# Adjacency-masked attention over 32 graphs: cycles of two heads, and transposes done by DMA

### What does this kernel compute?

```python
# layer 0: h = layernorm(x) * gamma + beta; q, k, v = split(h @ w_qkv.T), 8 heads of 64
scores = einsum('bihd,bjhd->bhij', q, k) * 64 ** -0.5
scores = where((adj | eye)[:, None], scores, -1e9)
x = layernorm(x + (softmax(scores) @ v) @ w_out.T + b_out)
# layer 1: the same with q, k, v = x @ Wq, x @ Wk, x @ Wv, 4 heads of 64, mask adj (no eye)
x = layernorm(x + attention(x, adj) @ Wo + bo)
```

### What does the change do?

The unit of work becomes a pair of heads. A score product reads 64 rows of the unstacked queries and keys, three products a head, with the two heads' products (rows 0 to 63 and 64 to 127) in turn; the stacking DMAs go. There are four score banks, and one bank each for transposed probabilities and values. Of a pair, the even head's probabilities are still transposed on TensorE; the odd head's are split into high and low parts first and both are transposed by one DMA (256 KB of float16). Inputs and attention outputs, too, are split first, their low parts on GpSimd, and transposed by DMA. Values of a pair are taken two cycles after its scores. The diff is cut to its core.

```diff
 LAYER0 = Layer(0, 8, 0,
-               [(0, QK, 0, 1), (1, QK, 1, 1), (2, QK, 2, 1), (3, QK, 3, 1), (3, ATTN_T, 0, -1),
-                (4, V, 0, 1), (4, ATTN_T, 1, -1), (5, INPUT_T, 0, 2), (5, OUT_BEGIN, 0, -1),
-                (6, OUT, 0, -1), (7, V, 1, 1)])
+               [(0, V, 1, 0), (1, OUT_BEGIN, 0, -2), (2, OUT, 0, -2), (3, QK, 0, 1), (4, QK, 1, 1), (5, QK, 2, 1),
+                (6, QK, 3, 1), (7, V, 0, 1)])
 LAYER1 = Layer(1, 4, 8 * GRAPHS,
-               [(0, QK, 0, 2), (1, V, 0, 1), (1, INPUT_T, 0, 3), (2, ATTN_T, 0, -1), (2, QK, 1, 2),
-                (3, OUT, 0, -1)])
+               [(0, QK, 0, 1), (1, QK, 1, 1), (2, V, 0, 1), (3, OUT, 0, -2)])
 LAYERS = (LAYER0, LAYER1)
-TRANSITION = {GRAPHS - 1: [(0, QK, 0, 1), (1, QK, 1, 1), (2, INPUT_T, 0, 2), (3, ATTN_T, 0, -1),
-                           (3, ATTN_T, 1, -1), (4, V, 0, 1), (5, OUT, 0, -1), (6, QK, 0, 2), (7, QK, 1, 2),
-                           (7, INPUT_T, 0, 3)],
-              GRAPHS: [(0, QK, 0, 2), (1, V, 0, 1), (1, INPUT_T, 0, 3), (2, ATTN_T, 0, -1), (2, ATTN_T, 1, -1),
-                       (2, QK, 1, 2), (3, OUT, 0, -1)]}
+TRANSITION = {GRAPHS - 1: [(0, V, 1, 0), (1, OUT_BEGIN, 0, -2), (2, OUT, 0, -2), (3, QK, 0, 1), (4, QK, 1, 1),
+                           (7, V, 0, 1)]}
...
-        score_ps = [psum(f"score_ps{b}") for b in range(2)]
-        probT_ps = [psum(f"probT_ps{b}") for b in range(2)]
-        value_ps = [psum(f"value_ps{b}") for b in range(2)]
+        score_ps = [[psum(f"score_ps{turn}{b}") for b in range(2)] for turn in range(2)]
+        probT_ps, value_ps = psum("probT_ps"), psum("value_ps")
...
+            def transpose_odd(g, p):
+                if not g.live:
+                    return
+                turn = p % 2
+                sp.wait_ge(odd_lo_done[turn], g.pair_turn(p) + 1)
+                sp.sem_inc(sp_passed, 1)
+                if due(g.pair(p) - 1):
+                    sp.wait_ge(values_done, g.pair(p) - 1)
+                    sp.sem_inc(sp_passed, 1)
+                sp.dma_start_transpose(oddT[turn][:, :, :, :, :].rearrange("p s q k n -> p (s q k) n"),
+                                       prob_split[turn][:, :, :, :].rearrange("p s q n -> p (s q n)")).then_inc(
+                                           odd_loaded[turn], DMA)
...
+            def split_attention(g, half):
+                if not g.live:
+                    return
+                b = g.half_buffer(half)
+                pool.wait_ge(attn_hi_done, g.halves(half) + 1)
+                nc.gpsimd.tensor_tensor(attn_split[b][:, :, 1, :], attn[b][:, :, :], attn_split[b][:, :, 0, :],
+                                        ALU.subtract).then_inc(attn_lo_done, 1)
...
+            def odd_high(g, p):
+                if not g.live:
+                    return
+                act.wait_ge(probs, g.head(2 * p) + 2)
+                if due(g.pair_turn(p)):
+                    act.wait_ge(odd_loaded[p % 2], DMA * g.pair_turn(p))
+                nc.scalar.activation(prob_split[p % 2][:, 0], prob[p % 2][1][:, :, :], ACT.Copy).then_inc(odd_hi_done, 1)
+            def exponentials(g, p, b):
+                if not g.live:
+                    return
+                act.wait_ge(masked, g.head(2 * p) + b + 1)
+                if b and due(g.pair_turn(p)):
+                    act.wait_ge(odd_lo_done[p % 2], g.pair_turn(p))
+                if not b and due(g.pair(p) - 1):
+                    act.wait_ge(probT_done, g.pair(p) - 1)
+                for qt in range(NT):
+                    e = nc.scalar.activation(prob[p % 2][b][:, qt, :],
+                                             score_ps[p % 2][b][:, qt * NODES:(qt + 1) * NODES],
+                                             ACT.Exp, bias=low_max[:, p % 2, b, qt:qt + 1], scale=-1.0)
+                e.then_inc(probs, 1)
...
+                for p in range(it.layer.pairs):
+                    now, before = (Graph(it, 0), p), pairs_back(it, p, 1)
+                    high_parts(it, 2 * p - 1)
+                    split_attentions(it, p)
+                    even_high(*before)
+                    exponentials(*now, 0)
+                    exponentials(*now, 1)
+                    high_parts(it, 2 * p)
+                    odd_high(*now)
...
+            def odd_low(g, p):
+                if not g.live:
+                    return
+                dve.wait_ge(odd_hi_done, g.pair(p) + 1)
+                nc.vector.tensor_tensor(prob_split[p % 2][:, 1], prob[p % 2][1][:, :, :], prob_split[p % 2][:, 0],
+                                        ALU.subtract).then_inc(odd_lo_done[p % 2], 1)
+            def mask_pair(g, p):
+                if not g.live:
+                    return
+                if p == 0:
+                    dve.wait_ge(mask_ready, g.n + 1)
+                dve.wait_ge(scores_done, g.pair(p) + 1)
+                dve.sem_inc(dve_passed, 1)
+                for b in range(2):
+                    for qt in range(NT):
+                        sc = score_ps[p % 2][b][:, qt * NODES:(qt + 1) * NODES]
+                        e = nc.vector.tensor_tensor_reduce(sc, sc, mask[g.par][:, qt, :], -SCALE, BIG,
+                                                           ALU.add, ALU.min, low_max[:, p % 2, b, qt:qt + 1])
+                    e.then_inc(masked, 1)
...
+                for p in range(it.layer.pairs):
+                    now, before, older = (Graph(it, 0), p), pairs_back(it, p, 1), pairs_back(it, p, 2)
+                    low_parts(it, 2 * p - 2)
+                    odd_low(*before)
+                    output_statistics(it, 2 * p - 2)
+                    mask_pair(*now)
+                    low_parts(it, 2 * p - 1)
+                    invert_sums(*older)
+                    even_low(*before)
+                    output_statistics(it, 2 * p - 1)
+                    normalise_pair(*older)
+                    if it.layer is LAYER0 and p == (0 if it.fixed and it.j == FIRST_J else 2):
+                        input_statistics(Graph(it, 3))
...
-            def scores(g, h):
-                n = g.head(h)
-                if g.is_number(0) and h < 2:
-                    pe.wait_ge(first_stacked[h], 4 * DMA)
-                if h < 2 and not g.is_number(0) or g.is_number(0) and 2 <= h < 4:
-                    pe.wait_ge(stacked[g.par][h % 2], 4 * DMA * (g.turn + 1))
-                if due(n - 1):
-                    pe.wait_ge(probs, n - 1)
+            def scores(g, p):
+                if not g.live:
+                    return
+                pe.wait_ge(work_read, through(QK, p, g))
+                if due(g.head(2 * p) - 2):
+                    pe.wait_ge(probs, g.head(2 * p) - 2)
+                at = qk_place(g, p)
                 for qt in range(NT):
-                    dst = score_ps[h % 2][:, qt * NODES:(qt + 1) * NODES]
-                    stack, swap = qk_stack[g.par][:, h % 2, h // 2, :], k_swap[g.par][:, h % 2, h // 2, :]
-                    q = stack[:, qt * P:(qt + 1) * P]
-                    nc.tensor.matmul(dst, q, stack[:, NODES:], start=True, stop=False)
-                    m = nc.tensor.matmul(dst, q, swap, start=False, stop=True)
+                    terms = ((qk_hi, qk_hi), (qk_hi, qk_lo), (qk_lo, qk_hi))
+                    for n, (q, k) in enumerate(terms):
+                        for b in range(2):
+                            rows = slice(HD * b, HD * b + HD)
+                            m = nc.tensor.matmul(score_ps[p % 2][b][:, qt * NODES:(qt + 1) * NODES],
+                                                 q[rows, at, qt * P:(qt + 1) * P], k[rows, at, NODES:],
+                                                 start=n == 0, stop=n == len(terms) - 1)
                 m.then_inc(scores_done, 1)
-            def transpose_probs(g, h):
-                n, b = g.head(h), h % 2
-                pe.wait_ge(probs, n + 1)
-                if due(n - 1):
-                    pe.wait_ge(probT_lo_done, n - 1)
...
+            def values(g, p):
+                if not g.live:
+                    return
+                ly, turn = g.layer, p % 2
+                pe.wait_ge(probT_lo_done, g.pair(p) + 1)
+                pe.wait_ge(odd_loaded[turn], DMA * (g.pair_turn(p) + 1))
+                if due(g.pair(p)):
+                    pe.wait_ge(attn_done, g.pair(p))
+                for b in range(2):
+                    h = 2 * p + b
+                    for qt in range(NT):
+                        at = (qt * 2 + b) * VW
+                        dst = value_ps[:, at:at + VW]
+                        for kt in range(NT):
+                            if b:
+                                p_hi, p_lo = oddT[turn][:, 0, qt, kt, :], oddT[turn][:, 1, qt, kt, :]
+                            else:
+                                p_hi = probT_hi[turn][:, kt, qt * P:(qt + 1) * P]
+                                p_lo = probT_lo[turn][:, kt, qt * P:(qt + 1) * P]
```

(163 more changed lines are left out.)

493 lines of the change are left out of this document (216 added, 277 removed).

### What does the profiler show before the change?

How to read it: one execution, slowest core, us unless ns; L and a number is a source line. 1 busy time by engine, 2 the same in 40 slices (tenths; PEclk the granted TensorE clock), 3 DMA queues, 4 the chain that set the end, 5 groups by cost and what they waited for, 6 DMA issues and landing times. The chain is left out here.

```text
span 1109.6 us, 38148 instructions
## 1 busy us (share of the span) xinstructions
PE 1064.0 (96%) x12544; PEld 943.0 (85%) x12544; DVE 1018.2 (92%) x3208; ACT 830.6 (75%) x1801; POOL 432.8 (39%) x619
## 2 busy tenths in 40 slices
PE   3799999999999999999999999999999999999995
PEld 2588888888888888888888887889999999999984
DVE  4789999999999999999999999889999999999995
ACT  3667777777887787778778777667777777777774
POOL 5234433443343344334433433223434343434342
PEclk9899999999999999999999999999999999999998
DMA  6553455355435534543554365345555565556551
GB/s 174 114 114 90 98 133 122 87 111 136 103 87 129 133 87 99 131 119 87 113 139 98 87 134 130 80 111 134 153 143 154 141 156 138 152 143 155 138 141 48
DMA packets 136630, 134.45 MB, mean 121 GB/s; under 512 B 29056, under 2 KB 107648, under 8 KB 136576
## 3 DMA queue, kind: packets, MB, share of 16 engines
q1 hardware_dynamic: 136576, 133.74, 49.9%
HBM read 24.64 MB, written 8.39 MB: 30 GB/s over the span
## 5 line engine op out<-in xcount | busy, mean ns | idle before, releaser
L672 ACT ACTIVATE prob<-score_ps,low_max 128x256 f32<-128x256 f32 x768 | 324.0, 482 | 0.3 <-DVE low_max L798 0.3
L663 ACT ACTIVATE probT_hi<-probT_ps 128x512 f16<-128x512 f32 x384 | 228.9, 596 | 103.3 <-PE probT_ps L946 103.3
L798 DVE CUSTOM_DVE_ANT_0 score_ps<-score_ps,mask 128x256 f32<-128x256 f32 x768 | 305.1, 438 | 0.5 <-PE score_ps L935 0.5
L773 DVE TENSOR_TENSOR probT_lo<-probT_ps,probT_hi 128x512 f16<-128x512 f32 x384 | 261.1, 680 | 10.5 <-ACT probT_hi L663 10.5
L946 PE MATMUL probT_ps<-ident,prob 128*128 128x128 f32 x1536 | 231.6, 273 | 6.7 <-ACT prob L672 6.7
L834 PE MATMUL work_ps<-hT_hi,w_hi 128*128 128x256 f16 x768 | 210.9, 275 | 5.5 <-DVE hT_lo L730 2.3
L834 PE MATMUL work_ps<-hT_lo,w_hi 128*128 128x256 f16 x768 | 210.5, 274 | 0.0
L834 PE MATMUL work_ps<-hT_hi,w_lo 128*128 128x256 f16 x768 | 210.5, 274 | 0.0
L946 PEld LDWEIGHTS probT_ps<-ident,prob 128*128 128x128 f32 x1536 | 181.2, 141 | 17.5 <-ACT prob L672 8.5
L934 PE MATMUL score_ps<-qk_stack 128*128 128x256 f16 x768 | 189.0, 273 | 5.6 <-DMA k_swap<-qk_hi 5.5
L935 PE MATMUL score_ps<-k_swap,qk_stack 128*128 128x256 f16 x768 | 188.9, 273 | 0.0
(11 more groups left out here) (64 smaller groups left out, 2342.2 us busy)
## 6 DMA issues: line engine op xcount, KB each, us to landing
qk_stack<-qk_hi SPq DMA_DIRECT2D x62, 256.0 KB, 3.5
qk_stack<-qk_lo SPq DMA_DIRECT2D x62, 256.0 KB, 4.1
x_in<-in_x SPq DMA_DIRECT2D x32, 256.0 KB, 3.3
x_res<-in_x SPq DMA_DIRECT2D x32, 256.0 KB, 3.3
mid<-y_out SPq DMA_DIRECT2D x32, 256.0 KB, 3.4
x_in<-mid SPq DMA_DIRECT2D x32, 256.0 KB, 2.4
qk_stack<-qk_hi SPq DMA_DIRECT2D x64, 128.0 KB, 2.3
qk_stack<-qk_lo SPq DMA_DIRECT2D x64, 128.0 KB, 2.4
```

Of the source, the lines that this page charges most:

```text
L663: nc.scalar.activation(probT_hi[1 - b][:, :, :], in_two(probT_ps[1 - b]), ACT.Copy).then_inc(probT_hi_done, 1)
L672: e = nc.scalar.activation(prob[b][:, qt, :], score_ps[b][:, qt * NODES:(qt + 1) * NODES], ACT.Exp, bias=low_max[:, b, qt:qt + 1], scale=-1.0)
L773: nc.vector.tensor_tensor(probT_lo[1 - b][:, :, :], in_two(probT_ps[1 - b]), probT_hi[1 - b][:, :, :], ALU.subtract).then_inc(probT_lo_don ...
L798: e = nc.vector.tensor_tensor_reduce(sc, sc, mask[gs.par][:, qt, :], -SCALE, BIG, ALU.add, ALU.min, low_max[:, 1 - b, qt:qt + 1])
```

### What were the times without the change?

| what | before |
|---|---|
| median time | 1109.2 us |
| span of the profiled execution | 1109.6 us |
| TensorE busy, products | 1064.0 us, 96% |
| VectorE busy | 1018.2 us, 92% |
| ScalarE busy | 830.6 us, 75% |
| GpSimd busy | 432.8 us, 39% |
| DMA, share of 16 engines | 49.9%, 134.45 MB moved |
| high part of transposed probabilities (ScalarE, 384 times) | 228.9 us, 596 ns each |
| high part of queries and keys (ScalarE, 192 times) | 114.7 us, 597 ns each |
| low part of transposed attention (VectorE, 96 times) | 65.5 us, 684 ns each |
| low part of transposed input (VectorE, 64 times) | 43.5 us, 679 ns each |
| residual plus bias (GpSimd, 64 times) | 81.6 us, 1274 ns each |

### What did the forecast say?

The prediction took the ring between VectorE and ScalarE in one pair cycle as the limit: 192 x 5.25 = 1008 us, plus some 20 us for start and end, giving 1030 us, range 960 to 1120.

### Did it help?

Faster: a run takes 7.6% less time than it did.

| | before | after |
|---|---|---|
| median | 1110.16 us (4 runs, 1108.25 to 1111.33) | 1025.81 us (4 runs, 1025.29 to 1027.96) |
| ratio to before | 1 | 0.9244, 95% interval 0.9226 to 0.9263 |
| span of the profiled execution | 1109.6 us | 1023.5 us |

What follows compares the result with a forecast made beforehand.

Steps and rivals of the forecast that it cites:

- TensorE sets the time before the change: Kernel before: TensorE is the limit, 96% busy, against VectorE 92% and ScalarE 75%.
- What TensorE sheds: Half the probability transposes (84 us), input and attention groups (70 us), cheaper scores: TensorE from 1064 to about 870 or 995 us.
- the two 64-row heads run side by side: Score products after the change: 2304 products cost 127 us if the heads run concurrently, 253 us if not; 169 us before.
- The ring between VectorE and ScalarE: One pair's cycle of mask, exponentials, high parts and odd low part: 5.0 us, with four handovers 5.2 to 5.3; the limit.
- VectorE's sum: VectorE loses low parts of inputs and attention (43.5 + 65.5 us), reaching about 909 us, 4.7 us a pair; not the limit.
- The transposing DMAs: They replace the stacking copies, 352 of 256 KB; for odd probabilities, up to 6 us of landing is hidden.
- the strongest way to the other side: Transposing DMAs take 2.5 to 3 us of queue each, values wait, time about 1180 us; chance of slower overall 0.21.

### Why was the prediction right in its time, and which steps failed?

The forecast was 1030 us (960 to 1120), the measured time 1025.8. The direction and the time hold; the chain of reasons holds only in part, and its errors cancelled.

**The main cause of the measured outcome: TensorE set the time before, and the change takes 3.0 of 21.8 us a graph from it in layer 0.** TensorE was busy 100% of layer 0 at 21.76 us a graph. Its own sum after the change is 18.7 us (20.49 us with the four even transposes of each pair done twice, when it is busy throughout, less 4 x 0.44 us). The graph takes 19.52 us, so 2.24 of the 3.0 us were gained, 72 of the 84 us. Relieving TensorE alone in the kernel before, by leaving out one of two score products, brought 35 us; relieving VectorE alone, by cutting the low parts of input and attention to 8 columns, brought 4 us. Both together brought 39 us: TensorE, with less work, then waited 0.8 us a graph in layer 0, more than half of it for the stacked copies of the keys, and 0.7 us in layer 1 at the attention transpose. The change removes these copies and takes input and attention transposes off TensorE, and that is the likely reason why it got more out of its relief (argued, not tested alone). The step of the prediction that TensorE sets the time before the change was right.

**What TensorE sheds** was forecast as 1064 to about 870 us if the two 64-row heads run side by side. They do. In the timeline of the kernel after, two products of 64 rows start together, every 0.11 us:

```profile
401.14 0.27 PE L1093 MATMUL score_ps<-qk_hi 64*128 64x256 f16 x2
401.25 0.27 PE L1093 MATMUL score_ps<-qk_lo,qk_hi 64*128 64x256 f16 x2
401.36 0.27 PE L1093 MATMUL score_ps<-qk_hi,qk_lo 64*128 64x256 f16 x2
401.56 0.66 PE L1108 MATMUL probT_ps<-ident,prob 128*128 128x128 f32 x4
...
405.45 0.27 PE L1019 MATMUL work_ps<-wo_hi,attnT 128*128 128x256 f16 x1
405.65 0.28 PE L1093 MATMUL score_ps<-qk_hi 64*128 64x256 f16 x2
```

The Trainium skill, "TensorE: Matmul & The Clock Gate", Part 3, says that products on different row groups of the array run concurrently; the trace agrees. The total is off all the same. By its own sum TensorE needs 32 x (18.7 + 9.4) = 900 us for the graphs; 32 x (21.76 + 11.18) = 1054 us before, less the 194 us that the forecast took off, would be 860. The missing term is the change of rows: in the lines above the first transpose starts 0.20 us after the last 64-row product instead of 0.11, and the first 64-row product 0.20 us after the last 256-column product of 128 rows instead of 0.11. With 0.05 us that the transposes between take longer, this is about 0.23 us a pair, 192 x 0.23 = 44 us (an estimate from these lines).

**The ring between VectorE and ScalarE** (mask, two exponentials, a high part, then the high and the low part of the odd head's probabilities, 5.25 us a pair) was named as the limit. This is the step that failed. Its terms were mis-sized: the mask of both heads was counted by durations as 4 x (0.438 + 0.140) = 2.3 us, but the mask instructions of the kernel after start 0.38 us apart, as the accumulator read (0.14 us) runs under the next one, so they take 1.5 us; with that the same terms come to about 4.45 us, less than the 4.88 us that a pair took in layer 0. And the odd low part (VectorE's subtraction) waited 2.9 us for its high part in the whole kernel, which a ring that sets the time would not allow. With that low part cut to 8 columns layer 0 fell from 19.52 to 19.03 us only, not to 17.1. In layer 0 TensorE (18.7 us) and VectorE (busy 95%) bound the graph together, with short handovers between them: in the list of waits of the kernel after, 100 to 500 us, VectorE waits for scores, and TensorE's weight loads wait for the low parts that free a bank:

```profile
DVE score_ps L966 <- PE score_ps L1093: 15.1, 41, 0.5
PEld work_ps L1019 <- DVE qk_lo L886: 15.1, 21, 0.7
```

**VectorE's sum** was forecast as 909 us, with 0.68 us for each odd low part. It measured 951 us: in layer 1 the odd low part takes 1.3 and 1.6 us, because it reads two SBUF tensors while GpSimd runs a wide float32 operation. VectorE is then busy 99.7% of layer 1, which gains 0.16 us a graph although TensorE's sum there is 9.4 us against 11.18 before. With GpSimd's operations in layer 1 made shorter and of one input, the kernel took 1001.7 us; and with TensorE's cycle made *longer* by the repeated transposes, which shifts the subtraction out of the collision, layer 1 fell from 11.02 to 10.26 us a graph. The two runs give back 0.76 and 0.90 us a graph, so the collision costs some 24 to 29 us in all, and it depends on where the instruction falls: in the run with the repeated transposes it was back at 0.68 us all through the stretch of layer 1 from 750 to 900 us.

**How the errors cancelled:** the forecast was 192 x 5.25 = 1008 us and 20 us for start and end. Measured per pair: 19.52 / 4 = 4.88 us in layer 0 and 11.02 / 2 = 5.51 us in layer 1. 128 x 4.88 + 64 x 5.51 = 977 us, and 49 us for start, passage and end. Layer 0 was overestimated by 47 us, layer 1 underestimated by 17 us, the ends by 29 us. That the sum came within 5 us of the measured time is luck.

**The transposing DMAs** were forecast to be hidden with up to 6 us of landing, and the strongest way to the other side was that they take 2.5 to 3 us of queue each. They landed in 3.2 us, held the queue for 1.25 to 1.30 us in the timeline (issues at 402.08 and 406.48 us), and the values waited 4.1 us for them in the whole kernel. That they would be hidden in the steady part was right, and the 2.5 to 3 us of the other side, a price that no row of the kernel before gave, was twice what they take. The price is in the packets: 434230 against 136630, and 68.9% of the DMA engines' time against 49.9%. Between 100 and 500 us TensorE waited for none of them. At the ends it did: 20.5 us for the first transposed input, which is part of the 49 us above, and 4.3 us for transposed attention near the end.

### What carries over to other kernels?

Price a chain of instructions on one engine by the distance of their starts in a timeline, not by the sum of their durations, above all where a short accumulator read follows each. When an operand moves from PSUM to SBUF, as the odd probabilities did here, check what GpSimd reads at that moment: a VectorE instruction with two SBUF inputs can stand until GpSimd's operation ends. Take the time per stage, here per graph of each layer; a good total hid that layer 1 had gained almost nothing.

### What did the runs show of the hardware?

A VectorE subtraction of two SBUF tensors, 0.68 us alone, took up to 1.6 us when GpSimd had started a float32 addition before it, and one of 16 columns, 0.17 us alone, took 1.15 us and ended 0.03 us after GpSimd's operation. The Trainium skill, "SBUF — State Buffer", section "Who interferes with whom", describes a port that VectorE's second SBUF input shares with GpSimd, which the one that comes second has to wait for; the runs agree. It works the other way round too: in the kernel after with the even head's transposes done twice, GpSimd's subtraction began at 857.03 us, 0.09 us after VectorE's, and took 1.62 us instead of 1.16. How long GpSimd holds VectorE depends on the operation. The mask (uint8, one input, 1.93 us) did not hold a subtraction that began 0.75 us or more after it. In the kernel after, VectorE:

```profile
416.10 0.68 DVE L952 TENSOR_TENSOR prob_split<-prob,prob_split 128x512 f16<-128x512 f32 x1
```

and GpSimd:

```profile
415.18 1.92 POOL L650 TENSOR_SCALAR mask<-adj_in 128x512 f32<-128x512 uint8 x1
```

The subtraction lies wholly inside the mask operation and keeps its 0.68 us. But one that began 0.16 us after the mask took 1.00 us, here in the kernel after with GpSimd's wide operations of layer 1 given one input, VectorE and GpSimd:

```profile
628.92 1.00 DVE L967 TENSOR_TENSOR prob_split<-prob,prob_split 128x512 f16<-128x512 f32 x1
```

```profile
628.76 1.93 POOL L660 TENSOR_SCALAR mask<-adj_in 128x512 f32<-128x512 uint8 x1
```

Behind the addition 0.55 us of the subtraction were left when GpSimd was done. By that measure the mask held VectorE until 629.92 - 0.55 = 629.37 us, the first 0.6 of its 1.93 us (an estimate from these lines). And when the subtraction began first (610.73 us in the kernel after), the mask that began 0.09 us later took 2.37 us.

Also unexpected: a change of rows on TensorE has a price. After 64-row products the first transpose starts 0.20 us after the last product, not 0.11 us, the way back to 64 rows costs the same, and the four transposes take 0.49 us until the first value product (415.80 to 416.29 us) against 0.44 us in the kernel before.
